# Dividing the attention probabilities on VectorE, and the last up projection in two column halves

## The chip, the cores and the metric

The kernel runs as one program on all 8 cores of one Trainium2 chip, four cores to a die. Each core computes one batch element and exchanges nothing with the others. The time is the device time of the slowest core in microseconds (us). TensorE (PE in the rows) multiplies matrices, VectorE (DVE) and ScalarE (ACT) work on elements, GpSimd (POOL) does small element work beside them, and SyncE (SP) issues the loads of the weights.

## The reference, cut to what matters

Two layers on a batch element `x` of 128 tokens by 512 channels, all in float32:

```python
x = x + L0_xattn(layernorm(x), ctx, ...)      # small attention over patches
x = x + L0_ffn(layernorm(x), ...)             # gated feed-forward, inner width 1376
x = x + L1_xattn(layernorm(x), ctx, ...)      # 32 query heads in 8 groups of 4, head width 128
x = x + L1_ffn(layernorm(x), ...)             # gated feed-forward with biases, inner width 512

# in L1_xattn, for each head:
probs = softmax(rmsnorm(q) @ rmsnorm(k).T * scale + mask)
out = probs @ v                               # then the output projection Wo
# L1_ffn:
x12 = x @ w12.T + b12
x1, x2 = split(x12, 2)                        # "gate" and "up"
return (silu(x1) * x2) @ w3.T + b3            # "down"
```

The change touches the division in the softmax of `L1_xattn`, and the last three lines.

## The kernel before, in words

Weights arrive as a stream of chunks (128 partitions by 4 parts of 512 columns) in the order of the list `STREAM`: `q0` to `q7` are query projections of the eight groups, `o0` to `o7` the output projections, and `G`, `U`, `D` the gate, up and down matrices of the last feed-forward. Many products are split to keep float32 accuracy at the faster number format: ScalarE rounds a weight unit to `w_hi` (line 348), VectorE computes the rest `w_lo` (line 526), and TensorE does three products for each part of 128 rows: high by high, high by low, low by high (lines 820 to 822). A part that is not split is one float32 product (line 825), which the trace shows as two passes.

The attention of layer 1 runs as a pipeline over steps `s`, written out by hand in the same order on each engine. For a group `g` TensorE computes the scores; VectorE masks them and takes the maximum (line 736); ScalarE takes the exponentials and their sums `den` (line 463); VectorE takes `rden`, the reciprocals of the sums (line 743); GpSimd multiplies `prob` by `rden` in place (line 334); TensorE turns `prob` by four transposes (line 850); VectorE copies the result out to `pT` (line 748); TensorE multiplies by `v` (line 1088); ScalarE and VectorE copy this out as `oT`, `oT_hi`, `oT_lo`; TensorE multiplies by `o{g}` (`output`). Between these VectorE also makes `w_lo` units, two squared-sum steps for the query norms, and `q_norm` (line 729), and GpSimd makes `rq`, the inverse roots for the query norms (line 329), ahead of the division in each step.

The biases of the last feed-forward are rounded by ScalarE (`bias_hi`, in the steps of `BIAS_STEPS`) and GpSimd computes their rests (`bias_lo`, line 341). TensorE adds them at the very start of the last feed-forward by products with a row of ones.

The last feed-forward is one chain: layernorm on VectorE with a power on GpSimd, two turns of the input, the gate `G` into bank 0, the up `U` into bank 1, then VectorE multiplies the two in two column halves (line 803), TensorE turns each half (line 1153), ScalarE copies each out (`gT`), and TensorE does the four parts of `D`. VectorE adds the result to `x` (line 690), and one transfer writes it out. The order of the work is fixed by the code; semaphores carry the waits.

Of the kernel before, what the change touches and what calls it, by code (L numbers as in the profile page):

```python
# [8 lines left out]
ALU = mybir.AluOpType  # L9
# [3 lines left out]
P = 128  # L13
# [50 lines left out]
def used(name):  # L64

    return AT[name] + 1
# [8 lines left out]
GATE = ["g0", "g1", "g2"]  # L75
UP = ["u0", "u1", "u2"]
HALF = D // 2
BIAS_STEPS = (3, 4, 5)
STEPS = KVH + 3
MADE_TO = (("q3", 0), ("q4", 2), ("q5", 2), ("q6", 2), ("q7", 2), ("o4", 0), ("o5", 0), ("o6", 0), ("o7", 0), ("U", 0),  # L80
           ("U", 2))
# [20 lines left out]
def build(nc, A, out):  # L102
    with ExitStack() as ctx:
# [66 lines left out]
        with ExitStack() as l1:  # L170
# [38 lines left out]
            sq_ready qsum_ready qvar_ready rq_ready qnorm_ready q_turned qT_ready  # L209
            s_done masked_ready exp_ready rden_ready pn_ready p_turned pT_ready  # L210
            pv_done oT_ready oT_hi_ready oT_lo_ready oT_rest_ready
            bias_hi_ready bias_lo_ready neg_mask_ready""".split()
        S = {n: ctx.enter_context(nc.semaphore(n)) for n in names}
        k0_in = [ctx.enter_context(nc.semaphore(f"k0_in{p}")) for p in range(KC)]
        w_in = [ctx.enter_context(nc.semaphore(f"w_in{i}")) for i in range(STAGES)]
# [11 lines left out]
        KT_BANKS = 4, 5  # L227
        Q_BANKS = 0, 1, 7
        G1T_BANKS = 6, 4
        QT_BANK, S_BANK, PT_BANK, OT_BANK, WO_BANK = 2, 3, 4, 5, 6  # L230

        def pair_cols(q):
# [54 lines left out]
        @block.gpsimd  # L287
        def _(pool):
            V = nc.gpsimd
            V.memset(zeros[:], 0.0).then_inc(S["zeros_ready"], 1)  # L290
            V.memset(neghalf[:], -0.5).then_inc(S["const_ready"], 1)
            V.memset(key_ones[:], 1.0).then_inc(S["ones_built"], 1)
            V.memset(sel_f32[:], 0.0).then_inc(S["sel_zero"], 1)
            V.memset(ident[:], 0.0).then_inc(S["ident_zero"], 1)
            V.memset(ones[:], 1.0).then_inc(S["const_ready"], 1)
            V.memset(v_aug[:], 0.0).then_inc(S["vaug_zero"], 1)  # L296
            V.memset(neg_pad[:], 0.0).then_inc(S["neg_zero"], 1)
            pool.wait_ge(S["sel_zero"], 1)
            V.affine_select(out=sel_f32[:].rearrange("p (h c) -> p h c", c=STACK),
                            in_=sel_f32[:].rearrange("p (h c) -> p h c", c=STACK),  # L300
                            compare_op=ALU.not_equal, fill=1.0, base=-3 * DH0,
                            pattern=[[0, 4], [1, STACK]], channel_multiplier=-1).then_inc(S["sel_built"], 1)
            pool.wait_ge(S["ident_zero"], 1)
            V.affine_select(out=ident[:], in_=ident[:], compare_op=ALU.not_equal, fill=1.0, base=0,
                            pattern=[[-1, P]], channel_multiplier=1).then_inc(S["ident_ready"], 1)

            def ln_power(i):
                pool.wait_ge(S["var_ready"], i + 1)
                V.tensor_tensor(rstd[:], vareps[:], neghalf[:, 0:1], ALU.pow).then_inc(S["ln_rstd"], 1)  # L309

            pool.wait_ge(S["const_ready"], 2)
            pool.wait_ge(S["vaug_zero"], 1)
            V.memset(v_aug[:, :, :, DH0:DH0 + 1], 1.0).then_inc(S["vaug_ready"], 1)
            ln_power(0)
            ln_power(1)

            pool.wait_ge(S["k_copied"], 2)
            V.tensor_tensor(k_norm[:], k_raw[:], k_raw[:], ALU.mult).then_inc(S["ksq_ready"], 1)
            pool.wait_ge(S["kvar_ready"], 1)
            V.tensor_tensor(krstd[:], kvar[:], neghalf[:], ALU.pow).then_inc(S["krstd_ready"], 1)  # L320
            pool.wait_ge(S["krstd_ready"], 1)
            V.tensor_tensor(k_norm[:], k_raw[:], krstd[:].unsqueeze(2).broadcast_to([P, KVH, HD]), ALU.mult)\
             .then_inc(S["knorm_ready"], 1)

            for s in range(STEPS):
                if s < KVH:

                    pool.wait_ge(S["qvar_ready"], s + 1)
                    V.tensor_tensor(rq[:], qvar[:], neghalf[:, 0:GROUP], ALU.pow).then_inc(S["rq_ready"], 1)  # L329
                if 1 <= s <= KVH:  # L330

                    g = s - 1
                    pool.wait_ge(S["rden_ready"], g + 1)
                    V.tensor_tensor(prob[:, g % 2], prob[:, g % 2],  # L334
                                    rden[:, g % 2].unsqueeze(2).broadcast_to([P, GROUP, P]), ALU.mult)\
                     .then_inc(S["pn_ready"], 1)
                if s in BIAS_STEPS:
                    i = BIAS_STEPS.index(s)
                    cols = slice(i * D, (i + 1) * D)
                    pool.wait_ge(S["bias_hi_ready"], i + 1)  # L340
                    V.tensor_tensor(bias_lo[:, cols], bias_in[:, cols], bias_hi[:, cols].bitcast(F32), ALU.subtract)\
                     .then_inc(S["bias_lo_ready"], 1)
            ln_power(3)
# [172 lines left out]
        def _(dve):  # L516
# [224 lines left out]
            def reciprocals(g):  # L741
                dve.wait_ge(S["exp_ready"], g + 1)
                V.reciprocal(rden[:, g % 2], den[:, g % 2]).then_inc(S["rden_ready"], 1)  # L743

            def turned_prob(g):
                dve.wait_ge(S["p_turned"], g + 1)
# [50 lines left out]
            normalize(3, 2)  # L797
            ln_low(3)
            dve.wait_ge(S["silu_ready"], NBLK + 1)
            dve.wait_ge(S["chunk_used"], used("U"))  # L800
            for j in range(2):
                half = slice(j * HALF, (j + 1) * HALF)
                V.tensor_tensor(gated[:, j, :HALF], ps[:, 1, half], silu[:, 0, half], ALU.mult)\
                 .then_inc(S["gated_ready"], 1)
            add_to_x(DOWN_BANK, "D")

# [1 line left out]
        def _(pe):  # L808
# [184 lines left out]
            def ln_turn(i):  # L993
                for half in range(2):
                    pe.wait_ge(S["xn_ready"], 2 * i + 1 + half)
                    turn(LN_BANKS[half], lambda k: xn[:, (2 * half + k) * P:(2 * half + k + 1) * P], 2)\
                        .then_inc(S["ln_turned"], 1)
# [14 lines left out]
            def project(name, bank, parts=range(KC), start=True):  # L1012
                w = WIDTH.get(name, D)
                for k in parts:
                    part(name, k, ps[:, bank, :w], token_rows(name, k), start and k == 0, k == KC - 1)
# [122 lines left out]

            pe.wait_ge(S["bias_hi_ready"], 4)
            pe.wait_ge(S["bias_lo_ready"], 3)  # L1140
            for i, bank in enumerate((0, 1, DOWN_BANK)):
                cols = slice(i * D, (i + 1) * D)
                T.matmul(ps[:, bank], ones_r[:], bias_hi[:, cols], start=True, stop=False)
                T.matmul(ps[:, bank], ones_r[:], bias_lo[:, cols], start=False, stop=False)

            ln_turn(3)
            project("G", 0, start=False)
            project("U", 1, start=False)

            for j in range(2):  # L1150
                pe.wait_ge(S["gated_ready"], NBLK + j + 1)
                for k in range(2):
                    last = T.transpose(heads(G1T_BANKS[j])[:, k], gated[:, j, k * P:(k + 1) * P], ident[:])
                last.then_inc(S["g_turned"], 1)
            for k in range(KC):
                pe.wait_ge(S["gT_ready"], k // 2 + 1)
                part("D", k, ps[:, DOWN_BANK], (gT[:, k],), False, k == KC - 1)

# [89 lines left out]
```

## Time and profile before

| | us |
|---|---|
| median of 3 runs | 177.85 (177.15 to 178.13) |
| profiled execution, slowest core, whole time | 176.41 |
| its span, first to last instruction | 174.6 |
| spans of cores 0, 1, 4, 5 | 174.6, 174.6, 174.0, 173.7 |
| spans of cores 2, 3, 6, 7 | 160.1, 160.0, 161.6, 161.4 |
| TensorE busy on core 0 | 165.2 (95% of the span) |
| VectorE, ScalarE, GpSimd busy | 111.3, 92.6, 42.9 |

The span is the time between the first and the last instruction of a core. The time of a run lies 1.8 us above the span of its slowest core. Four cores have a mean granted TensorE clock of 0.84 to 0.85 of full speed, and four of 0.99. The first four are the slow ones, so they set the time. Rows below are of core 0 where nothing else is said. A matmul's end is modelled in a trace, so the distance between two starts says more than the duration in a row.

### The profile page before, as it was taken

The numbers are of one execution on the slowest core, as the hardware profiler recorded it, in microseconds if no ns is written. First come the engines' busy times: TensorE is split into PE (matmuls) and PEld (weight loads), VectorE is DVE, ScalarE is ACT, GpSimd is POOL, SyncE is SP. The second block draws the span as 40 slices with busy tenths as digits, with TensorE's granted clock in tenths as the row PEclk, the third lists the DMA queues.
The fourth block names the chain that finished last, engine by engine and source line by source line (L and its number), as shares of the span: only waits on it lengthen the run. The fifth ranks groups of instructions, "written<-read, shape, count | busy, mean of one in ns | idle before, by whom it ended". The sixth has DMA issues, their size and how long they took to land.

```text
span 174.6 us, 2262 instructions; the slowest of 8 cores (160.0 to 174.6 us)
## 1 busy us (share of the span) xinstructions
PE 165.2 (95%) x711; PEld 109.0 (62%) x711; DVE 111.3 (64%) x228; ACT 92.6 (53%) x184; POOL 42.9 (25%) x40
## 2 busy tenths in 40 slices
PE   6999998999999999999999999999999998979892
PEld 2575564458897754488585776887866654535640
DVE  1489447898979267658749996999557355541101
ACT  2452373998732465376478978856365742123110
POOL 8100000600640000420424473528245040010000
PEclk9999999998888888888888888888888888865888
DMA  5788999999999999999999646660000000000001
GB/s 136 129 246 260 327 334 327 316 314 298 291 351 342 334 343 342 349 330 357 312 345 357 212 188 240 240 214 34 0 0 0 0 0 4 0 0 0 0 0 60
DMA packets 7694, 34.62 MB, mean 198 GB/s; under 512 B 1410, under 2 KB 2690, under 8 KB 4100
## 3 DMA queue, kind: packets, MB, share of 16 engines
q1 hardware_dynamic: 7394, 34.45, 60.3%
q8 instruction: 6, 0.10, 0.3%
q10 hardware_dynamic: 290, 0.04, 0.1%
q14 instruction: 4, 0.03, 0.1%
HBM read 34.22 MB, written 0.26 MB: 198 GB/s over the span
## 4 chain that ended last, share of the span: by engine, by line
PE 79%; issue 9%; DVE 6%; POOL 3%; ACT 1%; POOLq 0%; DVEq 0%
PE ps L825 18%; PE ps L820 11%; PE ps L821 11%; PE ps L822 11%; PE ps L844 7%; PE ps L850 6%; PE ps L1075 5%; PE ps L1088 4%; PE ps L904 2%; DVE neg_pad L612 1%; PE ps L939 1%; POOL prob L334 1%; PE ps L1024 1%; PE ps L890 1%; POOL v_aug L296 1%
## 5 line engine op out<-in xcount | busy, mean ns | idle before, releaser
L526 DVE TENSOR_TENSOR w_lo<-stage,w_hi 128x1024 fp32r<-128x1024 f32 (+2 forms) x39 | 51.8, 1359 | 2.9 <-ACT w_hi L348 2.9
L348 ACT ACTIVATE w_hi<-stage 128x1024 fp32r<-128x1024 f32 (+2 forms) x39 | 37.9, 1014 | 3.0 <-PE ps L822 1.9
L820 PE MATMUL ps<-w_hi,hT_hi 128*128 128x512 f32 (+1 forms) x46 | 23.6, 513 | 0.0
L334 POOL TENSOR_TENSOR prob<-prob,rden 128x512 f32<-128x512 f32 x8 | 14.6, 1819 | 29.5 <-DVE rden L743 29.5
L825 PE MATMUL ps<-stage,hT 128*128 128x512 f32 x36 | 19.5, 699 | 0.3 <-ACT hT L348 0.2
L822 PE MATMUL ps<-w_lo,hT_hi 128*128 128x512 f32 (+1 forms) x46 | 19.4, 422 | 0.0
L821 PE MATMUL ps<-w_hi,hT_lo 128*128 128x512 f32 (+1 forms) x46 | 19.4, 422 | 0.0
L844 PE MATMUL ps<-stage,ctxT 128*128 128x512 f32 x32 | 17.6, 662 | 0.0
L329 POOL TENSOR_TENSOR rq<-qvar,neghalf 128x4 f32<-128x4 f32 x8 | 9.0, 1121 | 32.5 <-DVE qvar L724 32.3
L463 ACT ACTIVATE prob<-prob,negmax 128x128 f32<-128x128 f32 x32 | 12.4, 389 | 4.7 <-DVE negmax L736 4.7
L825 PE MATMUL ps<-stage,oT 128*128 128x512 f32 x24 | 13.8, 704 | 0.5 <-ACT oT L348 0.5
L825 PEld LDWEIGHTS ps<-stage,hT 128*128 128x128 f32 x36 | 7.7, 219 | 10.1 <-issue 8.9
L820 PEld LDWEIGHTS ps<-w_hi,hT_hi 128*128 128x128 f32 x46 | 10.3, 223 | 3.1 <-issue 2.0
L821 PEld LDWEIGHTS ps<-w_hi,hT_lo 128*128 128x128 f32 x46 | 10.2, 222 | 3.1 <-issue 2.0
L1075 PEld LDWEIGHTS ps<-kT,qT 128*128 128x128 f32 x64 | 9.9, 222 | 2.3 <-ACT qT L348 1.9
L822 PEld LDWEIGHTS ps<-w_lo,hT_hi 128*128 128x128 f32 x46 | 10.1, 220 | 1.8
L309 POOL TENSOR_TENSOR rstd<-vareps,neghalf 128x1 f32<-128x1 f32 x3 | 1.7, 559 | 38.7 <-DVE vareps L581 26.7
L748 DVE COPY pT<-ps 128x512 f32<-128x512 f32 x8 | 5.5, 687 | 8.1 <-PE ps L850 8.1
L820 PE MATMUL ps<-w_hi,oT_hi 128*128 128x512 f32 x20 | 10.2, 511 | 0.0
L1075 PE MATMUL ps<-kT,qT 128*128 128x128 f32 x64 | 9.9, 307 | 0.0
L1088 PE MATMUL ps<-pT,v 128*128 128x512 f32 x16 | 9.8, 699 | 0.0
L348 ACT ACTIVATE qT<-ps 128x512 f32<-128x512 f32 x8 | 4.8, 594 | 8.7 <-PE ps L850 8.7
(146 smaller groups left out, 271.7 us busy)
## 6 DMA issues: line engine op xcount, KB each, us to landing
stage<-in_weights SPq DMA_DIRECT2D x28, 1024.0 KB, 16.7
stage<-in_weights SPq DMA_DIRECT2D x2, 704.0 KB, 24.6
stage<-in_weights SPq DMA_DIRECT2D x4, 256.0 KB, 9.6
stage<-in_weights SPq DMA_DIRECT2D x1, 768.0 KB, 16.6
x<-in_x SPq DMA_DIRECT2D x1, 256.0 KB, 2.8
wst<-in_wst SPq DMA_DIRECT2D x1, 256.0 KB, 3.7
ctx_nat<-in_ctx SPq DMA_DIRECT2D x1, 256.0 KB, 4.5
ctxT<-in_ctxT SPq DMA_DIRECT2D x1, 256.0 KB, 8.3
```

The source lines that it names most:

```text
L334: V.tensor_tensor(prob[:, g % 2], prob[:, g % 2], rden[:, g % 2].unsqueeze(2).broadcast_to([P, GROUP, P]), ALU.mult)\
L348: return nc.scalar.activation(o, i, ACT.Copy)
L463: e = nc.scalar.activation(prob[:, g % 2, h], prob[:, g % 2, h], ACT.Exp, bias=negmax[:, g % 2, h:h + 1], scale=-1.0, accum_out=den[:, g % ...
L526: V.tensor_tensor(w_lo[:, at, a:b, :w], stage[:, at, a:b, :w], w_hi[:, s, a:b, :w].bitcast(F32), ALU.subtract).then_inc(S["lo_ready"], 1)
L820: T.matmul(o, s_hi, m_hi, start=start, stop=False)
L821: T.matmul(o, s_lo, m_hi, start=False, stop=False)
L822: last = T.matmul(o, s_hi, w_lo[:rows, slot_of(name), p, cols], start=False, stop=stop)
L825: last = T.matmul(o, src[0], stage[:rows, slot_of(name), p, cols], start=start, stop=stop)
L844: last = T.matmul(ps[:, KV_BANKS[i]], ctxT[:, p], stage[:, slot_of(name), p], start=p == 0, stop=p == KC - 1)
L850: last = T.transpose(heads(bank)[:, k], src(k), ident[:])
L1075: last = T.matmul(heads(S_BANK)[:, h], qT[:, g % 2, h], kT[:, g], start=True, stop=True)
L1088: T.matmul(ps[:, OT_BANK], v[:, g], pT[:, g % 2].rearrange("p h n -> p (h n)"), start=True, stop=True)\
```

## The change

Three edits. First, the division by the softmax sums goes from GpSimd to VectorE: `reciprocals(g)` waits for its own reciprocal and then multiplies `prob` by it. Second, `BIAS_STEPS` goes from steps 3, 4, 5 to 6, 7, 8, which moves both the rounding on ScalarE and the rest on GpSimd. Third, `U` is computed in two column halves into two banks, each with its own signal. The turn of the first gated half stands ahead of the last up part of the second half, and the turn of the second gated half stands behind the first down part.

```diff
-BIAS_STEPS = (3, 4, 5)
+BIAS_STEPS = (6, 7, 8)
...
+        UP_BANKS = 1, 2
...
-                if 1 <= s <= KVH:
-
-                    g = s - 1
-                    pool.wait_ge(S["rden_ready"], g + 1)
-                    V.tensor_tensor(prob[:, g % 2], prob[:, g % 2],
-                                    rden[:, g % 2].unsqueeze(2).broadcast_to([P, GROUP, P]), ALU.mult)\
-                     .then_inc(S["pn_ready"], 1)
...
                 V.reciprocal(rden[:, g % 2], den[:, g % 2]).then_inc(S["rden_ready"], 1)
+                dve.wait_ge(S["rden_ready"], g + 1)
+                V.tensor_tensor(prob[:, g % 2], prob[:, g % 2], rden[:, g % 2].unsqueeze(2).broadcast_to([P, GROUP, P]),
+                                ALU.mult).then_inc(S["pn_ready"], 1)
...
-            dve.wait_ge(S["chunk_used"], used("U"))
             for j in range(2):
                 half = slice(j * HALF, (j + 1) * HALF)
-                V.tensor_tensor(gated[:, j, :HALF], ps[:, 1, half], silu[:, 0, half], ALU.mult)\
+                if j == 0:
+                    dve.wait_ge(S["up_half_done"], 1)
+                else:
+                    dve.wait_ge(S["chunk_used"], used("U"))
+                V.tensor_tensor(gated[:, j, :HALF], ps[:, UP_BANKS[j], :HALF], silu[:, 0, half], ALU.mult)\
                  .then_inc(S["gated_ready"], 1)
...
-            project("U", 1, start=False)
...
+            def up_half(j, parts):
+                for k in parts:
+                    last = part("U", k, ps[:, UP_BANKS[j], :HALF], token_rows("U", k), False, k == KC - 1,
+                                cols=slice(j * HALF, (j + 1) * HALF), done=j == 1 and k == KC - 1)
+                return last
...
+            up_half(0, range(KC)).then_inc(S["up_half_done"], 1)
+            up_half(1, range(3))
+            turn_half(0)
+            up_half(1, range(3, KC))
+            down_part(0)
+            turn_half(1)
+            for k in range(1, KC):
+                down_part(k)
```

On TensorE, at the end of the program, stood this after the gate (the last rows of the up products, the four turns, the four down parts):

```order
L820 MATMUL ps<-w_hi,hT_hi 128x512
L821 MATMUL ps<-w_hi,hT_lo 128x512
L822 MATMUL ps<-w_lo,hT_hi 128x512
L1153 MATMUL ps<-ident,gated 128x128 x4
L825 MATMUL ps<-stage,gT 128x512 x4
```

And now, on the same engine and from the sixth up product of the second half on:

```order
L822 MATMUL ps<-w_lo,hT_hi 128x256
L820 MATMUL ps<-w_hi,hT_hi 128x256
L821 MATMUL ps<-w_hi,hT_lo 128x256
L822 MATMUL ps<-w_lo,hT_hi 128x256
L1154 MATMUL ps<-ident,gated 128x128 x2
L820 MATMUL ps<-w_hi,hT_hi 128x256
L821 MATMUL ps<-w_hi,hT_lo 128x256
L822 MATMUL ps<-w_lo,hT_hi 128x256
L825 MATMUL ps<-stage,gT 128x512
L1154 MATMUL ps<-ident,gated 128x128 x2
L825 MATMUL ps<-stage,gT 128x512 x3
```

The 12 up products of 512 columns became 24 of 256, and other products now stand around both pairs of turns.

On VectorE, where steps 8 and 9 of the attention meet (the last division and what follows), stood:

```order
L748 COPY pT<-ps 128x512
L743 RECIPROCAL rden<-den 128x4
L526 TENSOR_TENSOR w_lo<-stage,w_hi 128x1024
L759 TENSOR_TENSOR oT_lo<-ps,oT_hi 128x256
```

and now:

```order
L745 COPY pT<-ps 128x512
L737 RECIPROCAL rden<-den 128x4
L739 TENSOR_TENSOR prob<-prob,rden 128x512
L520 TENSOR_TENSOR w_lo<-stage,w_hi 128x1024
L756 TENSOR_TENSOR oT_lo<-ps,oT_hi 128x256
```

The division stands between the reciprocal and the next `w_lo` unit, as it does for all eight groups.

## Rows read from the trace of the kernel before

**Rows 1.** The page: busy time of TensorE; its granted clock in 40 slices.

```profile
PE 165.2 (95%) x711; PEld 109.0 (62%) x711; DVE 111.3 (64%) x228; ACT 92.6 (53%) x184; POOL 42.9 (25%) x40
PEclk9999999998888888888888888888888888865888
```

**Rows 2.** Spans and granted clocks of single cores.

```profile
core 0: 174.6 us, clock 0.842
core 1: 174.6 us, clock 0.848
core 2: 160.1 us, clock 0.989
```

**Rows 3.** Stretch from 110 to 120 us: busy time by engine, TensorE clock, DMA.

```profile
110.00:120.00 10.00, 10.00 (x46) 8.11 (x45) 9.96 (x20) 7.40 (x18) 5.06 (x4) 0.81 0.55 202
```

**Rows 4.** Timeline, last division of attention: start, duration, engine, line, operation.

```profile
139.93 0.17 DVE L743 RECIPROCAL rden<-den 128x4 f32<-128x4 f32 x1
140.17 1.93 POOL L334 TENSOR_TENSOR prob<-prob,rden 128x512 f32<-128x512 f32 x1 [4.54 <-DVE rden L743]
140.69 1.22 PE L1088 MATMUL ps<-pT,v 128*128 128x512 f32 x2
141.94 0.38 ACT L348 ACTIVATE oT<-ps 128x256 f32<-128x256 f32 x1 [2.64 <-PE ps L1088]
142.16 0.75 PE L850 MATMUL ps<-ident,prob 128*128 128x128 f32 x4 [0.25 <-POOL prob L334]
142.74 0.70 PE L825 MATMUL ps<-stage,oT 128*128 128x512 f32 x1
```

**Rows 5.** Timeline of VectorE and GpSimd around three divisions.

```profile
82.75 1.04 POOL L334 TENSOR_TENSOR prob<-prob,rden 128x512 f32<-128x512 f32 x1 [6.08 <-DVE rden L743]
107.35 5.40 DVE L526 TENSOR_TENSOR w_lo<-stage,w_hi 128x1024 fp32r<-128x1024 f32 x3
107.51 1.93 POOL L334 TENSOR_TENSOR prob<-prob,rden 128x512 f32<-128x512 f32 x1 [3.80 <-DVE rden L743]
109.40 2.26 POOL L341 TENSOR_TENSOR bias_lo<-bias_in,bias_hi 1x512 fp32r<-1x512 f32 x1
126.30 1.20 DVE L526 TENSOR_TENSOR w_lo<-stage,w_hi 128x1024 fp32r<-128x1024 f32 x1
```

**Rows 6.** Timeline, step 3: a copy on VectorE and the product behind it.

```profile
97.58 0.68 DVE L748 COPY pT<-ps 128x512 f32<-128x512 f32 x1
98.54 1.23 PE L1088 MATMUL ps<-pT,v 128*128 128x512 f32 x2
```

**Rows 7.** Timeline, up products to the end: first and last of 12, then all.

```profile
161.93 0.43 PE L820 MATMUL ps<-w_hi,hT_hi 128*128 128x512 f32 x1
...
164.82 0.43 PE L822 MATMUL ps<-w_lo,hT_hi 128*128 128x512 f32 x1
165.36 0.76 DVE L803 TENSOR_TENSOR gated<-ps,silu 128x256 f32<-128x256 f32 x2 [7.37 <-PE ps L822]
165.84 0.82 PE L1153 MATMUL ps<-ident,gated 128*128 128x128 f32 x4 [0.59 <-DVE gated L803]
166.37 0.71 ACT L348 ACTIVATE gT<-ps 128x256 f32<-128x256 f32 x2 [3.63 <-PE ps L1153]
166.81 4.49 PE L825 MATMUL ps<-stage,gT 128*128 128x512 f32 x8
171.34 0.69 DVE L690 TENSOR_TENSOR x<-x,ps 128x512 f32<-128x512 f32 x1 [5.22 <-PE ps L825]
```

**Rows 8.** Timeline: first and last of 12 products of 352 columns.

```profile
48.32 0.35 PE L820 MATMUL ps<-w_hi,hT_hi 128*128 128x352 f32 x1
...
50.31 0.35 PE L822 MATMUL ps<-w_lo,hT_hi 128*128 128x352 f32 x1
```

**Rows 9.** Stretch from 152 to 162 us on core 0, then on core 1.

```profile
152.00:162.00 10.00, 8.74 (x22) 5.15 (x22) 3.15 (x7) 2.68 (x4) 0.56 (x1) 0.60 0.00 0
152.00:162.00 10.00, 8.65 (x24) 4.93 (x23) 3.15 (x7) 2.62 (x4) 0.56 (x1) 0.71 0.00 0
```

More of the change, by code:

```diff
@@ L211, in build @@
             pv_done oT_ready oT_hi_ready oT_lo_ready oT_rest_ready
-            bias_hi_ready bias_lo_ready neg_mask_ready""".split()
+            bias_hi_ready bias_lo_ready up_half_done neg_mask_ready""".split()
         S = {n: ctx.enter_context(nc.semaphore(n)) for n in names}
@@ L1140, in _, with turn_half @@
             pe.wait_ge(S["bias_lo_ready"], 3)
[L1141 to L1147, printed above, removed]
-            project("U", 1, start=False)
-            for j in range(2):
+            for bank, first, w in ((0, 0, D), (UP_BANKS[0], D, HALF), (UP_BANKS[1], D + HALF, HALF), (DOWN_BANK, 2 * D, D)):
+                T.matmul(ps[:, bank, :w], ones_r[:], bias_hi[:, first:first + w], start=True, stop=False)
+                T.matmul(ps[:, bank, :w], ones_r[:], bias_lo[:, first:first + w], start=False, stop=False)
+            def up_half(j, parts):
[3 more added lines that the diff above has]
+                return last
+            def turn_half(j):
                 pe.wait_ge(S["gated_ready"], NBLK + j + 1)
@@ L1154, in _, with down_part @@
                 last.then_inc(S["g_turned"], 1)
-            for k in range(KC):
+            def down_part(k):
                 pe.wait_ge(S["gT_ready"], k // 2 + 1)
                 part("D", k, ps[:, DOWN_BANK], (gT[:, k],), False, k == KC - 1)
+            ln_turn(3)
+            project("G", 0, start=False)
+            up_half(0, range(KC)).then_inc(S["up_half_done"], 1)
[6 more added lines that the diff above has]
+                down_part(k)
 def kernel(**inputs):
```

## The prediction, written before the changed kernel ran

> **What bounds the kernel now.** I read the page first: TensorE is busy for 95% of the span, and its granted clock stands at eight tenths from the tenth slice on [rows 1]. The spans by core came second. Cores 0 and 1 take 174.6 us at a mean clock near 0.85 and core 2 takes 160.1 us at 0.99 [rows 2], so the kernel ends when the cores with the lowered clock end, and only what shortens TensorE's own row there counts. The windows by stage came third: between 110 and 120 us TensorE is busy for all of 10 us at clock 0.81, and VectorE for 9.96 [rows 3]. TensorE sets the pace and VectorE has hardly any room, which makes the first edit dangerous. Last I read two stretches of the timeline where TensorE has holes: the last division [rows 4] and the end of the last feed-forward [rows 7].
>
> **Division on VectorE, what it takes away.** TensorE needs each division for its turn of `prob`. In seven of eight groups the division on GpSimd ends 2.9 to 6.0 us before that turn in the timeline of core 0, so nothing is won there. The last one is late. TensorE's product with `v` starts at 140.69 and streams two passes of 0.525, to 141.74. The turns start at 142.16, when GpSimd has ended (140.17 + 1.93 = 142.10). That is a hole of 142.16 − 141.74 = 0.42 us. On VectorE the division would start at 139.93 + 0.17 + 0.04 = 140.14 and, at 0.69 (below), end at 140.83, 0.9 us before it is needed. The hole goes, but something else is late next: the following product reads `oT`, which ScalarE ends at 141.94 + 0.38 = 142.32. The turns would run from 141.74 to 142.27 and the product start at 142.38 instead of 142.74 [rows 4]. **Gain 0.36 us.** Every later instruction of this chain moves with it, since its copies wait for TensorE.
>
> **What it adds.** Eight multiplications of 128x512 on VectorE. No row shows this one. A 1024-wide subtraction of two SBUF operands takes 1.20 [rows 5], half of that is 0.60 as the lower end; a 512-wide one with a PSUM operand takes 0.69 [rows 7]; the upper end is 1.93, what the same multiplication took on GpSimd when it met VectorE [rows 5]. I take 0.69, as its shape is the same, and 0.08 for the wait on the reciprocal, which the `w_lo` unit now overlaps. That is 0.77 for a group.
>
> **What it gives back.** GpSimd's division takes 1.04 alone but 1.93 next to a `w_lo` unit, while the unit that started first keeps its 1.20; three units in a row take 5.40 instead of 3 × 1.20 = 3.60 [rows 5]. So the two engines exclude each other: GpSimd waits for the unit under way, then the second unit waits for GpSimd, from 108.55 to at most 109.44. I take 0.8 of these 0.89, and the other 1.0 of the 1.80 for the bias rest, which does the same to the third unit.
>
> Groups 1, 2 and 4 have two `w_lo` units behind the division: +0.77 − 0.8, about 0 each. Group 3 has three, and the bias rest besides: +0.77 − 0.8 − 1.0 = −1.0. Groups 0, 5, 6, 7 have one unit or none: +0.77 each, where VectorE has holes of 1.4 us and more. The nearest thing TensorE waits for is `pT` of step 3, ready at 98.26 for a product at 98.54 [rows 6]: 0.28 us of room against 0. The `w_lo` units lie 4.8 us or more ahead of their first product in the timeline of this stage. **Cost 0; 0.49 for step 3 alone if the give-back isn't there** (0.77 − 0.28).
>
> **Bias steps.** In steps 6 to 8 GpSimd's rest runs right behind `rq` (or alone in step 8), while VectorE works on PSUM operands, and is done some 14 us before TensorE asks for it. The rounding on ScalarE (0.61) now stands ahead of the exponentials of those steps. ScalarE has 1.7, 0.9 and 0.4 us of idle there in the timeline; the third step has 0.61 + 0.29 to hide in 0.4, which makes the last exponential 0.5 us later (139.8 for 139.3), and the reciprocal starts at 139.93 for another reason, behind a copy. **Cost 0**, at worst 0.1.
>
> **The halves.** Is a product of 256 columns half of one of 512? Two starts of 512 columns lie (164.82 − 161.93)/11 = 0.263 apart [rows 7], two of 352 columns (50.31 − 48.32)/11 = 0.181 [rows 8]. Both are 0.513 ns a column with nothing left over, each with its weight load. I take 0.131 for 256 columns, 24 × 0.131 = 3.15, the same sum. The Trainium skill (TensorE: Matmul & The Clock Gate, "The mechanism" of packing small matmuls) says that a weight load overlaps a matmul in flight only when it goes to another row group of the array. By that rule each product here would carry its load, and the zero remainder speaks against it.
>
> The tail, from the first up product at 161.93, with lags from [rows 7] (stream end to VectorE 165.36 − 165.08 = 0.28; one half of the gating with its signal 0.48; turn to ScalarE's copy 0.27; copy to product 0.44):
> - First half ends 161.93 + 1.58 = 163.51; gated at 163.79 to 164.25. The gate's silu was done before.
> - Nine products of the second half to 164.69, the first turns to 164.95, three products to 165.34.
> - First `gT` ready: 164.95 + 0.27 + 0.44 = 165.66. TensorE waits 0.32, then down part 0 to 166.71.
> - Second half gated: 165.34 + 0.28 + 0.46 = 166.08, in time. Turns to 166.97, down part 1 to 168.02, its last `gT` (167.68) in time, parts 2 and 3 to 170.12.
> - Before: 166.81 + 8 × 0.525 = 171.01. **Gain 0.89 us.** The bias products keep their column sum.
>
> **Sum.** 176.41 − 0.36 − 0.89 = 175.16 in the profiled execution's own terms. That execution lies 1.44 under the median of the runs shown, which is the measure asked for: 177.85 − 1.25 = **176.6 us**.
>
> **A term of its own: the low clock.** After the layernorm's hole the granted clock falls from 0.81 to 0.50 (1.2 GHz of 2.4). Over 152 to 162 us the mean is 0.60 on core 0 and 0.71 on core 1 [rows 9], so about 6.8 and 3.3 us were spent at 0.50. The difference of 3.5 us is worth 3.5 × (1 − 0.50/0.81) = 1.3 us of TensorE's work. The change doesn't touch this hole, but moves it 0.36 us, and which core gets the long stretch can differ. It may eat the gain or add to it.
>
> **The rivals.**
> - **The gain is eaten or half there**, 177.5 (177.0 to 178.2): a core at the end of the field gets the long low clock (−1.25 + 1.3 = 0), or only one of the gains comes. For it: cores 0 and 1 end together with stretches of unlike length. Against: the long one appears on one core of four.
> - **VectorE becomes the bound**, slower. If the multiplication takes 1.93 as on GpSimd, a group costs 2.0, or +1.2 with the give-back. The timeline leaves `pT` 0.28, 1.2, 0.6, 1.2, 1.1 and 0.7 us of room in steps 3 to 8. So step 3 waits 1.2 − 0.28 = 0.9, steps 4 to 6 nothing, step 7 2.0 − 1.1 = 0.9 and step 8 1.3, in all 3.1 us: 177.85 + 3.1 − 1.25 = 179.7. It decides the sign from about 1.35 us for a group on, where these waits reach 1.25. Against it: every 512-wide instruction on VectorE shows 0.69 or less.
> - **The last division is still late** (the change doesn't do what it says): if the exponentials came 0.9 us later. Then −0.89 alone: 177.0.
>
> **How the numbers follow.** Both gains as worked out: 0.62, time 176.0 to 177.1. Gain eaten or half: 0.19. Loads show: 0.06. Division still late: 0.04. VectorE bound or another delay on TensorE: 0.09. About 0.5% of 177.85 (0.89 us) is what a measurement can tell from no change. Of the first case 0.52 lies under 176.96 and 0.10 above; the second gives 0.05 faster, 0.12 same, 0.02 slower; the loads and the late division 0.03 faster, 0.07 same; the last 0.01 same, 0.08 slower. Faster 0.60, same 0.30, slower 0.10. The range goes from 175.4 (both gains, and a short low clock on the slowest core) to 178.2; the likeliest case's own is 176.0 to 177.1.
>
> **What would show it.** Right: the turns of the last `prob` start as soon as the product with `v` has streamed, and the next product waits for `oT`; a division of 0.6 to 0.7 on VectorE; no `w_lo` unit over 1.3 us in groups 1 to 4; up products 0.131 apart; 8.2 us from the first up product's start to the stream end of the last down part, where 9.1 stand now. Wrong: TensorE waiting for `q_norm` or `pT` on the low-clock cores, 256-wide products more than 0.15 apart, or a stretch at 0.50 near 7 us on every slow core.

## The result

The changed kernel took 175.65 us (median of 8 runs, 174.98 to 176.14), the kernel before 177.24 (10 runs, 176.53 to 178.13). The ratio is 0.9885 with a 95% interval of 0.983 to 0.9939: 1.15% faster, where 176.6 us and 0.7% were forecast. A ratio compares only executions whose cores were in the same state of the clocks, so it can differ from the quotient of two medians (here 0.9910). The time lies in the range that was given, 175.4 to 178.2, and 0.95 us under the forecast.

The profiled execution took 175.61 us, 0.80 less than that of before (176.41). This is the page after, to be laid beside [rows 1], and three rows of the spans by core beside [rows 2]:

```profile
span 173.8 us, 2298 instructions; the slowest of 8 cores (157.3 to 173.8 us)
PE 165.2 (95%) x725; PEld 109.7 (63%) x725; DVE 112.9 (65%) x236; ACT 92.7 (53%) x184; POOL 25.4 (15%) x32
PEclk9999999998888888888888888888888888885888
...
L520 DVE TENSOR_TENSOR w_lo<-stage,w_hi 128x1024 fp32r<-128x1024 f32 (+2 forms) x39 | 47.5, 1249 | 2.9 <-ACT w_hi L342 2.9
```
```profile
core 0: 173.8 us, clock 0.851
...
core 3: 158.0 us, clock 0.989
...
core 7: 157.3 us, clock 1.000
```

GpSimd has dropped from 42.9 to 25.4 us. VectorE has taken up eight divisions, but its 39 `w_lo` units cost 47.5 us where they cost 51.8. TensorE is busy for 95%, as before.

**The last division.** The timeline of core 0 after, to be laid beside [rows 4]:

```profile
141.19 0.17 DVE L737 RECIPROCAL rden<-den 128x4 f32<-128x4 f32 x1
141.40 0.69 DVE L739 TENSOR_TENSOR prob<-prob,rden 128x512 f32<-128x512 f32 x1
141.96 1.22 PE L1088 MATMUL ps<-pT,v 128*128 128x512 f32 x2
...
143.00 0.70 PE L850 MATMUL ps<-ident,prob 128*128 128x128 f32 x4
143.21 0.38 ACT L342 ACTIVATE oT<-ps 128x256 f32<-128x256 f32 x1 [2.48 <-PE ps L1088]
143.65 2.39 PE L825 MATMUL ps<-stage,oT 128*128 128x512 f32 x4
```

From the start of the product with `v` to the turns it is now 143.00 − 141.96 = 1.04 us, against 1.47, and to the next product 143.65 − 141.96 = 1.69 against 2.05. The turns wait for nothing, and the product behind them waits for `oT`. That is the forecast 0.36 us. The absolute times are no guide here: this core 0 was already 0.96 us late at its first product that reads `x` (6.84 us against 5.88) and 1.28 us at 14.29. From 75 to 140 us its instructions on TensorE stand 1.27 us later than before, constantly.

**The tail.** The same core, beside [rows 7]:

```profile
162.16 0.30 PE L820 MATMUL ps<-w_hi,hT_hi 128*128 128x256 f32 x1
162.30 0.31 PE L821 MATMUL ps<-w_hi,hT_lo 128*128 128x256 f32 x1
...
164.05 0.43 DVE L803 TENSOR_TENSOR gated<-ps,silu 128x256 f32<-128x256 f32 x1 [5.33 <-PE ps L822]
164.97 0.43 PE L1154 MATMUL ps<-ident,gated 128*128 128x128 f32 x2
165.84 0.42 DVE L803 TENSOR_TENSOR gated<-ps,silu 128x256 f32<-128x256 f32 x1 [1.37 <-PE ps L822]
165.88 1.34 PE L825 MATMUL ps<-stage,gT 128*128 128x512 f32 x2
167.04 0.44 PE L1154 MATMUL ps<-ident,gated 128*128 128x128 f32 x2
167.31 3.33 PE L825 MATMUL ps<-stage,gT 128*128 128x512 f32 x6
170.67 0.69 DVE L684 TENSOR_TENSOR x<-x,ps 128x512 f32<-128x512 f32 x1 [4.40 <-PE ps L825]
```

From the first up product to the last addition: 170.67 − 162.16 = 8.51 us against 171.34 − 161.93 = 9.41, a gain of 0.90 (forecast 0.89). The halves start 0.13 us apart, half of the 0.263 of a full product. TensorE still waits about 0.3 us for the first `gT`.

**Between the two.** From the last layernorm's turns on TensorE to the first up product this core took 162.16 − 156.10 = 6.06 us, where it took 161.93 − 155.07 = 6.86 before. Its stretch from 152 to 162 us has a mean clock of 0.71, where [rows 9] had 0.60:

```profile
152.00:162.00 10.00, 8.65 (x27) 4.93 (x26) 3.15 (x7) 2.62 (x4) 0.56 (x1) 0.71 0.00 0
```

So of this pair of executions the second gained 0.36 + 0.90 us by the two edits and 0.80 by a shorter stretch at the low clock, and lost 1.27 by the late start and 0.12 before the turns. That comes to 0.67 of the 0.80. The 0.80 is thus no measure of the edits; the distances above are.

**The exclusion of VectorE and GpSimd.** Step 4 after, beside the 5.40 us of [rows 5]:

```profile
109.34 3.49 DVE L520 TENSOR_TENSOR w_lo<-stage,w_hi 128x1024 fp32r<-128x1024 f32 x3
114.43 1.01 POOL L330 TENSOR_TENSOR rq<-qvar,neghalf 128x4 f32<-128x4 f32 x1 [9.54 <-DVE qvar L718]
```

Three units take 3.49 us in a row. So 1.91 us come back to VectorE in this step for 0.77 given; I had counted on 1.8.

Each run also records the span and the mean clock of every core, and the rest of this text reads them by group: **lowered cores**, with a clock held at 0.81 (means 0.835 to 0.855), and **full-clock cores**, with a single stretch at 0.50 behind the last layernorm (means 0.984 to 0.995; cores at 1.000 and near 0.976 are in neither group). How many are lowered went with the chip and the execution, not with the kernel: two, four or six of eight in the first measure, none, two or four on a second chip, none but once on a third, and all eight on a fourth but for a few executions. Over the three later chips the kernel before takes 174.70 ± 0.06 us (mean and standard error, 163 records) on lowered cores and 160.59 ± 0.06 (179) on full-clock ones. The changed kernel in the first measure, over 13 executions: 173.18 ± 0.09 (60) and 157.82 ± 0.20 (30). The second group gained 2.8 us and the first 1.5. The two sides of this comparison come from different chips, though; of the kernel before, the first measure has the cores of one execution alone (174.6, 174.6, 174.0, 173.7 for the lowered ones), so the 1.5 is not told from 1.25 here.

### The profile page after: what moved, and what is told of

Its sections match the earlier page's. It is cut to its first block, busy times and chain, and to the rows that moved or that the text cites. A ratio compares the mean times of both kernels' runs of the same rounds, so it can differ in the third digit from the quotient of the medians.

```text
span 173.8 us, 2298 instructions; the slowest of 8 cores (157.3 to 173.8 us)
## 1 busy us (share of the span) xinstructions
PE 165.2 (95%) x725; PEld 109.7 (63%) x725; DVE 112.9 (65%) x236; ACT 92.7 (53%) x184; POOL 25.4 (15%) x32
## 4 chain that ended last, share of the span: by engine, by line
PE 61%; DMA 13%; issue 10%; SPq 8%; ACT 4%; DVE 1%; POOL 1%; POOLq 0%
PE ps L825 13%; DMA stage<-in_weights 13%; PE ps L820 10%; PE ps L821 10%; PE ps L822 10%; PE ps L844 5%; PE ps L850 5%; PE ps L1075 4%; PE ps L1088 4%; SPq L261 3%; SPq L272 2%; SPq L262 1%; ACT w_hi L342 1%; PE ps L1024 1%; ACT L411 1%
## 5 line engine op out<-in xcount | busy, mean ns | idle before, releaser
L520 DVE TENSOR_TENSOR w_lo<-stage,w_hi 128x1024 fp32r<-128x1024 f32 (+2 forms) x39 | 47.5, 1249 | 2.9 <-ACT w_hi L342 2.9
L820 PE MATMUL ps<-w_hi,hT_hi 128*128 128x512 f32 (+2 forms) x50 | 24.1, 482 | 0.0
L821 PE MATMUL ps<-w_hi,hT_lo 128*128 128x512 f32 (+2 forms) x50 | 19.9, 398 | 0.0
L822 PE MATMUL ps<-w_lo,hT_hi 128*128 128x512 f32 (+2 forms) x50 | 19.9, 398 | 0.0
L820 PEld LDWEIGHTS ps<-w_hi,hT_hi 128*128 128x128 f32 x50 | 11.0, 221 | 2.9 <-issue 2.0
L821 PEld LDWEIGHTS ps<-w_hi,hT_lo 128*128 128x128 f32 x50 | 10.9, 219 | 2.9 <-issue 2.0
L822 PEld LDWEIGHTS ps<-w_lo,hT_hi 128*128 128x128 f32 x50 | 10.9, 218 | 1.5
L844 PEld LDWEIGHTS ps<-stage,ctxT 128*128 128x128 f32 x32 | 6.0, 205 | 4.3 <-issue 3.9
L821 PE MATMUL ps<-w_hi,oT_lo 128*128 128x512 f32 x20 | 8.7, 434 | 0.0
```

Of the source, the lines that this page charges most:

```text
L520: V.tensor_tensor(w_lo[:, at, a:b, :w], stage[:, at, a:b, :w], w_hi[:, s, a:b, :w].bitcast(F32), ALU.subtract).then_inc(S["lo_ready"], 1)
L820: T.matmul(o, s_hi, m_hi, start=start, stop=False)
L821: T.matmul(o, s_lo, m_hi, start=False, stop=False)
L822: last = T.matmul(o, s_hi, w_lo[:rows, slot_of(name), p, cols], start=False, stop=stop)
L844: last = T.matmul(ps[:, KV_BANKS[i]], ctxT[:, p], stage[:, slot_of(name), p], start=p == 0, stop=p == KC - 1)
```

## The experiments

**Each part alone** (second chip, mostly full-clock cores). Theory: on lowered cores the last division gives 0.36 and the halves 0.89, the bias steps nothing. Rival: the bias steps or the division give something more by freeing VectorE.

```diff
 # e1_halves: before, with the last up product in halves only (that part of the change's diff)
 # e2_div_bias: before, with
-BIAS_STEPS = (3, 4, 5)
+BIAS_STEPS = (6, 7, 8)
 # and the multiplication out of GpSimd's program and into reciprocals(g)
 # e3_div_only: e2 with BIAS_STEPS = (3, 4, 5)
 # e4_bias_only: before with BIAS_STEPS = (6, 7, 8)
```

> The kernel before with the up halves and their turns alone; division on GpSimd and bias steps 3 to 5 as before. Theory A (the terms of the prediction are right, and the rest of the difference is the base and the low clock): 0.9 us under the kernel before, ratio about 0.995; in the trace 8.5 us from the first up product to the last addition on VectorE, where the kernel before has 9.4, and the turns of the last group still 1.47 us behind the start of the product with v. Theory B (the halves bring more than the tail shows): 1.3 us or more.

> The kernel before with the division on VectorE and the bias steps 6 to 8, without the halves. Theory A: 0.36 us under the kernel before, ratio about 0.998, not told apart from none by the times; in the trace the turns of the last group 1.04 us behind the start of the product with v, and no hole on TensorE that the changed kernel doesn't have. Theory C (the division is worth more than its last wait, as TensorE was held elsewhere): 0.7 us or more, ratio 0.996 or under.

> Division on VectorE, bias steps left at 3 to 5. Theory A: same time as with the bias steps moved, within what can be measured, since VectorE's lateness of up to 1 us per bias rest falls into room that TensorE doesn't see; the w_lo units of those steps that meet the bias rest stretch from 1.2 to about 2.2 us. Rival D (the bias steps carry part of the gain): 0.5 us slower than with both, with TensorE waiting for q_norm or pT in steps 4 to 6.

> The kernel before with the bias steps at 6 to 8 alone. Theory A: no difference to the kernel before (ratio 1.000), even though the w_lo units of steps 3 to 5 lose some 1 us of stretching each where they met the rest; the last exponential some 0.5 us later with the division on GpSimd behind it, so at worst 0.3 us slower at the last turns of prob. Rival D: 0.5 us faster.

Ratios to the kernel before, whose median was 165.15 us on this chip. Differences of full-clock cores are taken to the 160.59 above:

| Kernel | us | ratio, 95% | full-clock cores | lowered cores |
|---|---|---|---|---|
| halves | 165.17 | 0.9973 (0.9925 to 1.0021) | 159.88 ± 0.12, −0.7 | 173.76 ± 0.31 (8 records) |
| division and bias | 162.77 | 0.9891 (0.9823 to 0.9959) | 158.56 ± 0.16, −2.0 | 173.90 ± 0.28 (6) |
| division | 176.07 | 0.9934 (0.984 to 1.0028) | 159.05 ± 0.14, −1.5 | 174.41 ± 0.23 (14) |
| bias | 164.05 | 0.9943 (0.9897 to 0.9989) | 159.34 ± 0.12, −1.2 | 174.32 ± 0.18 (12) |

The lowered cores of before on this chip took 174.50 ± 0.15 (32 records). There the bias steps give −0.2 ± 0.2, as forecast; the other three have too few records to tell 0.4 from 0.9. (The division's median of 176.07 comes from executions in which some cores were lowered.) By the times of whole executions the halves alone, and the division alone, are not told from no change, as their intervals reach over 1.

On full-clock cores the picture is another: the bias steps alone, which I had priced at nothing, give 1.2 us, and the division 1.5 where 0.36 was forecast. The windows show where. The stretch from 100 to 110 us on full-clock cores: core 2 of before, core 1 of the kernel with the bias steps alone, core 3 of the changed kernel. After the window and its length, each engine's busy time (TensorE, its weight loads, VectorE, ScalarE, GpSimd) with its count, then the clock.

```profile
100.00:110.00 10.00, 9.14 (x48) 6.77 (x46) 9.96 (x19) 7.19 (x17) 5.15 (x3) 1.00 0.95 336
```
```profile
100.00:110.00 10.00, 10.00 (x51) 7.75 (x51) 9.96 (x21) 7.33 (x16) 3.94 (x3) 1.00 0.78 286
```
```profile
100.00:110.00 10.00, 10.00 (x54) 7.98 (x52) 9.79 (x23) 7.55 (x19) 1.01 (x1) 1.00 0.99 327
```

Between 100 and 110 us VectorE is busy for 9.96 us before, and TensorE for only 9.14 of 10: here VectorE sets the pace. With GpSimd's bias rest gone TensorE is busy throughout. One step of it in the timeline, from the turn of one `q_norm` to the next, first before (core 2), then with the bias steps alone (core 1):

```profile
100.03 5.39 DVE L526 TENSOR_TENSOR w_lo<-stage,w_hi 128x1024 fp32r<-128x1024 f32 x3
100.09 0.60 PE L850 MATMUL ps<-ident,q_norm 128*128 128x128 f32 x4
102.09 2.25 POOL L341 TENSOR_TENSOR bias_lo<-bias_in,bias_hi 1x512 fp32r<-1x512 f32 x1
...
105.82 0.50 PE L820 MATMUL ps<-w_hi,oT_hi 128*128 128x512 f32 x1 [0.61 <-DVE oT_lo L757]
...
108.84 0.68 DVE L729 TENSOR_TENSOR q_norm<-ps,rq 128x512 f32<-128x512 f32 x1
109.58 0.66 PE L850 MATMUL ps<-ident,q_norm 128*128 128x128 f32 x4 [0.26 <-DVE q_norm L729]
```
```profile
99.79 4.31 DVE L526 TENSOR_TENSOR w_lo<-stage,w_hi 128x1024 fp32r<-128x1024 f32 x3
100.31 0.60 PE L850 MATMUL ps<-ident,q_norm 128*128 128x128 f32 x4
107.50 0.69 DVE L729 TENSOR_TENSOR q_norm<-ps,rq 128x512 f32<-128x512 f32 x1
108.51 0.60 PE L850 MATMUL ps<-ident,q_norm 128*128 128x128 f32 x4
```

Before, GpSimd's 1x512 subtraction stretches VectorE's three units to 5.39 us, `oT_lo` and `q_norm` come late, and TensorE stands still 0.61 and 0.26 us for them by the brackets. (By starts it is more: products there follow 0.23 us apart, and these two come 1.00 and 0.66 us behind the ones before them.) The step takes 109.58 − 100.09 = 9.49 us. Without the subtraction the units take 4.31, `q_norm` has ended before TensorE asks for it, and the step takes 8.20.

The subtraction is not the whole cause. The same step with the division alone moved to VectorE and the subtraction left in place (core 0, full clock):

```profile
101.47 0.60 PE L846 MATMUL ps<-ident,q_norm 128*128 128x128 f32 x4
102.14 3.49 DVE L519 TENSOR_TENSOR w_lo<-stage,w_hi 128x1024 fp32r<-128x1024 f32 x3
...
109.96 0.66 PE L846 MATMUL ps<-ident,q_norm 128*128 128x128 f32 x4
```

It takes 109.96 − 101.47 = 8.49 us: GpSimd is free sooner, and its subtraction no longer meets the three units. So 1.29 us of this step are lost to the division and the subtraction one behind the other; moving either gives back 1.00 or 1.29 of it, and moving both gives 1.29 (8.20 with both moved, core 2).

The same step on the lowered core 0, before and then after:

```profile
108.03 0.70 PE L850 MATMUL ps<-ident,q_norm 128*128 128x128 f32 x4
...
117.50 0.70 PE L850 MATMUL ps<-ident,q_norm 128*128 128x128 f32 x4
```
```profile
109.29 0.70 PE L850 MATMUL ps<-ident,q_norm 128*128 128x128 f32 x4
...
118.77 0.70 PE L850 MATMUL ps<-ident,q_norm 128*128 128x128 f32 x4
```

9.47 and 9.48 us, without a wait in either: the products stream at 0.81, VectorE does not slow down with them, and what it loses to GpSimd fits into the difference. The collision is paid at full clock alone.

The last division at full clock, before (core 2), then with division and bias steps moved (core 2):

```profile
129.36 1.93 POOL L334 TENSOR_TENSOR prob<-prob,rden 128x512 f32<-128x512 f32 x1 [2.97 <-DVE rden L743]
129.71 1.02 PE L1088 MATMUL ps<-pT,v 128*128 128x512 f32 x2
131.34 0.66 PE L850 MATMUL ps<-ident,prob 128*128 128x128 f32 x4 [0.61 <-POOL prob L334]
```
```profile
128.65 0.69 DVE L738 TENSOR_TENSOR prob<-prob,rden 128x512 f32<-128x512 f32 x1
129.76 0.60 PE L846 MATMUL ps<-ident,prob 128*128 128x128 f32 x4
```

Here the wait before the turns was 0.61 us, more than the 0.25 of the lowered core in [rows 4]: TensorE comes sooner and GpSimd doesn't. From the start of the product with `v` to the turns it was 1.63 us and is now 0.85. The halves give 0.7 rather than 0.9; that this is because the part of the tail that streams is shorter is argued, not measured. The parts add to more than the whole (1.5 + 1.2 against 2.0 for division and bias steps), since both give back the same 1.0 us of the step above.

**The whole change at full clock, a fill, a new order, and a doubled division** (third chip, where before took 165.73 us). The third kernel takes up what the timeline after shows: in the last attention step TensorE waits for `oT`. The last product with `v` is issued ahead of the last two output parts of the group before it, and the copy of `pT` on VectorE goes ahead of a `w_lo` unit. The fourth repeats each division's multiplication into a buffer that isn't otherwise in use then.

```diff
 # e5_after_again: the changed kernel, nothing else
 # e6_fill: after +
+            for _ in range(4):
+                T.matmul(ps[:, 3], ones_r[:], bias_hi[:, 0:D], start=True, stop=True)
             ln_turn(3)
 # e7_reorder: after, VectorE:            # and TensorE:
-                lo(between)
+                if s != KVH + 1:
+                    lo(between)
...
                     turned_prob(s - 2)
+                if s == KVH + 1:
+                    lo(between)
...
+                if s == KVH + 1:
+                    times_v(s - 2)
                 if s >= 3:
...
-                if s <= KVH + 1:
+                if s <= KVH:
                     times_v(s - 2)
 # e8_div_twice: after, in reciprocals(g) +
+                V.tensor_tensor(silu[:, 1].rearrange("p (h n) -> p h n", h=GROUP), k_raw[:, 0:GROUP],
+                                rden[:, g % 2].unsqueeze(2).broadcast_to([P, GROUP, P]), ALU.mult)
```

> The changed kernel once more, as the control of this set and for a second measure of the gain against the kernel before on the same chip. Theory A: 1.25 us under the kernel before, ratio 0.993. Theory B or C: 1.7 us or more, ratio 0.990 or under.

> The changed kernel with four more products of 512 columns into an unused bank behind the bias products, in the hole of 1.36 us that TensorE has while the last layernorm is made; their result is not used. Theory E (the hole is what makes the granted clock fall to 0.50): the clock stays at 0.81 through the gate products, which save 3.4 us at 0.50 for 2.1 at 0.81, 1.2 us faster than the changed kernel. Rival F (the clock falls anyway, as the turns and the waits around them are enough, or only later): no difference, and the same stretch at 0.50 in the windows. The four products take 1.05 us, so nothing is delayed.

> The changed kernel with the last product with v put ahead of the split half of the output product before it (step 9), and VectorE's copy of the turned prob ahead of the w_lo unit there. Expected: the 0.65 us hole in which TensorE waits for oT of the last group goes, since 1.6 us of products now lie behind the product with v: 0.6 us faster. Rival: something else is late there (the copy to pT by VectorE), and the hole only moves: 0.0 to 0.3 us.

> The changed kernel with a second multiplication of the same size behind each division on VectorE (its result is not used), so each group costs VectorE 1.4 to 1.5 us. By the rooms read from the timeline of the kernel before (pT 0.28 us in step 3, 1.2 in steps 4 to 6, 1.1 and 0.7 behind them): TensorE waits 0.4 us in step 3, at most 0.2 in the later ones, 0.4 to 1.0 us slower than the changed kernel. Rival (VectorE has more room than that, or the clock's pace hides it): under 0.2 us. Rival the other way (lateness adds up over groups): 2 us or more.

| Kernel | us | ratio, 95% | full-clock cores |
|---|---|---|---|
| after again | 162.64 | 0.9797 (0.9715 to 0.9878) | 157.69 ± 0.14, −2.9 |
| fill, one row high | 161.49 | 0.9834 (0.9767 to 0.9901) | 157.88 ± 0.20 |
| new order | 160.89 | 0.9748 (0.9662 to 0.9834) | 156.80 ± 0.15 |
| division twice | 162.23 | 0.987 (0.9805 to 0.9935) | 159.26 ± 0.18 |

So the change is worth 2.0% on a chip whose cores run at full clock. Of its expectation that is Theory B or C (0.990 or under) and not A. The 2.9 us of its cores are the 2.0 of division and bias steps and the 0.7 of the halves; that is 2.7, with 0.2 within the errors. One of the six executions of the new order took 178.62 us, with cores 4 and 5 at mean clocks of 0.818 and 0.817.

The doubled multiplication costs 159.26 − 157.69 = 1.57 ± 0.23 us. That lies over the 0.4 to 1.0 that I expected and under the rival's 2. It isn't spread over the eight groups: from one turn of `q_norm` to the next, three steps on its core 2 are longer than on core 3 of the changed kernel (7.00 against 6.40 us, 8.76 against 8.20, 8.44 against 8.28), the first two with TensorE waiting for `q_norm`, and the others are the same. At full clock, with GpSimd out of the way, most of the added work is hidden and some is not: another 8 × 0.69 = 5.5 us of it on VectorE give back over half of what the change won. What it would cost on lowered cores was not measured.

The fill of one-row products brought no gain. On its core 0 the four run from 141.17 us on at a clock of 1.00, TensorE then waits about 0.5 us for `xn`, and the turns start at 142.74. The stretch behind them, from 143 to 146 us, holds the end of the turns and the first products with `G`:

```profile
143.00:146.00 3.00, 3.00 (x7) 1.46 (x6) 0.70 (x2) 2.55 (x4) 0.00 (x0) 0.51 0.00 0
```

The clock stands at 0.51 there all the same. Of the 48 records of a core 8 have a mean of 1.000 with the fill and 5 without it, which doesn't tell them apart, and the full-clock cores' spans are those of the kernel without it. The new order gives 0.9 ± 0.2 us.

**On a chip with all cores lowered** (fourth chip, before 177.73 us in 17 runs). Here the forecast meets the case it was made for. The fill is now of full height:

```diff
 # e9_control: the changed kernel; e10_reorder_again: e7's kernel; e12_both: e7's with e11's edit
 # e11_fill_full: after +
+            for _ in range(5):
+                T.matmul(ps[:, 3], oT_hi[:, 1, 0], oT_hi[:, 1].rearrange("p h n -> p (h n)"), start=True, stop=True)
             ln_turn(3)
```

> The changed kernel again, control of this set. By the spans of single cores in the runs so far: on cores at full clock with one low stretch 157.7 us where the kernel before has 160.6 (2.9 less), on cores whose clock the chip holds at 0.81 172.9 where it has 173.9 (1.0 less). Theory G (the gain depends on the clock: at full clock VectorE's chain stands behind TensorE's holes, at the lowered one TensorE hides it): the same differences here. Rival (the differences belong to the chip of each set): others than these.

> The changed kernel with the last product with v put ahead of the split half of the output product before it. From the set before: 0.9 us under the changed kernel on cores at full clock (156.8 against 157.7). Expected again, and 0.5 to 0.7 us on cores with the clock held at 0.81, of which that set had almost none. Rival: nothing at the lowered clock.

> The changed kernel with five products of 512 columns and full height (128 rows) in the hole ahead of the last layernorm's turns, results unused. Products of one row there (as the bias products are) left the fall of the clock to 0.50 as it was. Theory H (products of full height hold the clock up, those of one row don't): the granted clock stays at its level through the gate products, more cores with a mean clock of 1.000, and 1.2 us faster. Rival F (any hole with turns and waits around it lets the clock fall): same clock, same time, or up to 0.1 us slower.

> The changed kernel with both: the last product with v put ahead, and the five products of full height in the hole. If theory H holds, 0.7 + 1.2 = 1.9 us under the changed kernel; by rival F the same as the reorder alone, 0.7 to 0.9 us under it.

| Kernel | us | ratio, 95% | lowered cores |
|---|---|---|---|
| before | 177.73 | | 174.75 ± 0.06 |
| after again | 176.56 | 0.9932 (0.9903 to 0.9962) | 173.61 ± 0.07 |
| new order | 176.10 | 0.9897 (0.9854 to 0.994) | 172.81 ± 0.12 |
| fill of full height | 176.59 | 0.9899 (0.9836 to 0.9963) | 172.95 ± 0.16 |
| both | 174.88 | 0.9846 (0.9795 to 0.9898) | 172.12 ± 0.13 |

The changed kernel's ratio is 0.9932 and the cores' difference 1.14 ± 0.09 us. The forecast was 176.6/177.85 = 0.9930 and 1.25 us.

The new order gives another 0.8 ± 0.14 us. The place is behind the last group's product with `v`. The changed kernel (core 0) and the kernel with both edits (core 7):

```profile
147.75 1.22 PE L1088 MATMUL ps<-pT,v 128*128 128x512 f32 x2
149.45 2.39 PE L825 MATMUL ps<-stage,oT 128*128 128x512 f32 x4 [0.47 <-ACT oT L342]
```

```profile
145.78 1.23 PE L1091 MATMUL ps<-pT,v 128*128 128x512 f32 x2
...
146.34 0.92 PE L823 MATMUL ps<-w_hi,oT_hi 128*128 128x512 f32 x1
...
147.04 0.39 ACT L342 ACTIVATE oT<-ps 128x256 f32<-128x256 f32 x1 [1.36 <-PE ps L1091]
...
148.41 2.27 PE L828 MATMUL ps<-stage,oT 128*128 128x512 f32 x4
```

In the first, the product with `v` has streamed by 147.75 + 1.05 = 148.80 and TensorE stands still until 149.45. In the second, other output products run while ScalarE copies `oT`, which is done at 147.43 for a product at 148.41.

The fill of full height does work on the clock, in part. Two cores of that kernel between 152 and 162 us:

```profile
152.00:162.00 10.00, 9.79 (x42) 6.84 (x41) 3.15 (x7) 3.17 (x5) 0.56 (x1) 0.81 0.00 0
```
```profile
152.00:162.00 10.00, 9.95 (x31) 6.21 (x29) 4.37 (x8) 2.52 (x5) 0.56 (x1) 0.71 0.00 0
```

Core 0 (first) has no stretch at 0.50, core 6 has one. In the traced execution the five cores without one are those with a mean over 0.850, and none of the 94 records without a fill on this chip is over that. By this mark 20 of 42 lowered cores had none, at 172.15 ± 0.10 us, which is the expected 1.2 under the 173.36 ± 0.06 of cores with one short stretch and no fill; the 22 with one took 173.67 ± 0.19, which is no less than that. Since the time is that of the slowest of eight cores, a fill that works on half of them hardly shows in it (176.59 against 176.56, though its 95% interval leaves room for a gain). With both edits it is 24 of 48 (171.51 ± 0.14 us, and 172.73 ± 0.14 for the other half). It isn't shown that the height of the products is what matters: this fill has five products for four, ran at the lowered clock, and leaves no wait before the turns on core 0, where the other left 0.5 us. One of its executions took 182.95 us, with two cores at mean clocks of 0.798 and 0.811. That doesn't need the fill: an execution of the kernel with the division alone took 181.30 us with two cores at 0.807 and 0.812. What causes it stays open. Both edits together are the best version of the study: 174.88 us, 1.5% under the kernel before and, by its cores, 1.5 ± 0.15 us under the changed one, where 1.9 was expected if the fill worked on every core.

## Where the prediction held and where it failed

- **The base, 177.85 us: the step that failed for the time.** It was the median of three runs and lay 0.61 over the median of ten, 177.24; the prediction carried it as the 1.44 us between the profiled execution and that median, which is 0.83 by ten runs. From 177.24 the same two gains give 177.24 − 1.25 = 175.99. Against that base the forecast of 176.6 stood for a gain of 0.64 us, and 1.59 were measured. So 0.61 of the 0.95 us between forecast and result are the base, and 0.34 are left.
- **The last division, 0.36 us: right.** So were its sub-steps: the turns start behind the product, and `oT` is late next.
- **The tail, 0.89: right, 0.90 in the trace.** The zero remainder for the weight loads held: halves 0.13 apart.
- **VectorE takes 0.69 for the multiplication: right,** and 1.9 us come back in the step with three units. Nothing waits on lowered cores: `pT` of step 3 keeps its room of 0.29 us.
- **"Only what shortens TensorE's own row there counts": held where a lowered core is the slowest, and failed elsewhere.** Lowered cores set the time of the first measure, so this does not explain the 0.95 us. But it took the lowered cores of one execution for the kernel. [Rows 2] had core 2 at 160.1 us and 0.99 in plain sight, and the rows of that core show TensorE waiting on VectorE where core 0 has no waits. On a chip without lowered cores the change is worth 2.0%, with 1.2 us from the bias steps alone, **"Cost 0"** in the sum, and with the give-back on VectorE worth more than the 0.77 paid. The forecast's mechanism (the two engines exclude each other) was right; its worth was read at one clock only.
- **The low clock, 1.3 us for a long stretch: too high.** Cores with the long one take 0.84 us more before (175.31 ± 0.10 against 174.47 ± 0.06, a mean clock up to 0.843 taken as the long one) and 1.15 us more after (174.51 ± 0.14 against 173.36 ± 0.06, fourth chip). I worked it out as if TensorE streamed throughout the 3.5 us; where it waits or only pays latencies, a lower clock costs less (argued, not measured apart). "One core of four" held: 28% of 163 records before and 21% of 94 after.
- **The rivals.** The weight loads: refuted. Division still late: refuted. VectorE as the bound: didn't come, and doubled work on it costs 1.57 us at full clock, most of it in two steps that wait for `q_norm`. What it costs on lowered cores was not measured. Gain eaten: not seen.

What is left, 1.59 us in the first measure against 1.25, has no cause shown. Its interval ends at 0.9939, so 0.9930 is within it, and on the fourth chip, with more runs, the sum was met (1.14 ± 0.09). Fewer long stretches on its lowered cores may have helped the slowest core by some tenths: 9 of 60 after have a mean up to 0.843, but four more stand at 0.844. That is argued, not shown; how much of the difference is chance stays open.

The Trainium skill (TensorE: Matmul & The Clock Gate, "The mechanism" of packing small matmuls) says that a weight load overlaps a matmul in flight only when it goes to another row group; the prediction's rival of 177.9 us priced 12 more loads by it. The measured 0.13 us from one half to the next, each with its load, goes against it for this case.

## What to carry to other kernels

Where cores of one chip run at two clocks, do the sum for a core of each: an engine that isn't throttled is slack behind a slow TensorE and the bound behind a fast one. A small instruction on GpSimd, even on one partition, can hold up VectorE when both work on SBUF, above all behind another one: here the subtraction stretched three units by 1.08 us. Place it where VectorE works on PSUM operands or is idle. And take the base from many runs: three left an error of half the effect.

## What the runs showed of the hardware that was not expected

- A 1x512 subtraction on GpSimd beside VectorE's units takes 2.25 us, stretches three units from 4.31 to 5.39, and cost a full-clock core 1.29 us in one step behind a division on GpSimd (9.49 against 8.20) and 0.29 us with the division on VectorE (8.49 against 8.20).
- With five full-height products in the hole behind the bias products, about half of the lowered cores had no stretch at 0.50 (1.2 GHz); without them none of 94 records on that chip has a mean clock as high as theirs. Four one-row products at full clock made no difference that the runs can tell.
- Lowered cores are a matter of chip and execution: none, two, four, six or all eight. They came in pairs (0 and 1, 2 and 3, 4 and 5, 6 and 7): in the profiled executions of both kernels cores 0, 1, 4 and 5 were lowered and their neighbours on the same die were not.
